# A new order of calls on all five engines of a two-layer gated-attention kernel, without the dummy products on TensorE

## The edit

All calls and their functions stay, except `keep_clock`, whose calls are all gone. The order of calls in the lists of TensorE, VectorE, ScalarE, GpSimd and SyncE is new from end to end. Nearly all free-standing waits on TensorE (those written between calls) are gone or stand elsewhere; SyncE has one new wait, on `k_done`, and lost two. In the first stage the two `multiply_head` products and `multiply_gate(1)` move from ahead of the second layer norm chunk and `project_z(0)` to behind `project_q(0)`. Cut to the first stage, the stage between the layers and the end of TensorE's list, and to the beginnings of the others:

```diff
@@ SyncE
-            load_group(1); load_group(2); load_group(3)
-            sp.wait_ge(q_zeroed, 2)
-            spread_first(0); spread_first(1); spread_q(1); load_group(4); spread_q(2); load_group(5); spread_q(3)
...
-            sp.wait_ge(zeroed, 2)
...
+            load_group(1); load_group(2); spread_first(0); load_group(3); spread_first(1); spread_q(1); load_group(4)
...
+            sp.wait_ge(k_done, 15)
...
@@ ScalarE
-            square_x(0); square_x(1); log_x(0); exp_x(0); log_x(1); exp_x(1); split_hi(0); copy_hi(0); split_hi(1)
-            gate_exp(0); square_x(2); gate_log(0); copy_hi(1); log_x(2); gate_exp(1); exp_x(2); gate_log(1); decay_exp_q(0)
...
+            log_x(0); exp_x(0); split_hi(0); copy_hi(0); log_x(1); exp_x(1); gate_exp(0); split_hi(1); gate_log(0)
+            copy_hi(1); copy_v(0); square_x(2); gate_exp(1); copy_v(1); gate_log(1); decay_exp_q(0); decay_exp_k(0)
...
@@ VectorE
-            center(0); prepare_norm(0); center(1); copy_gate_weight(0, pC); weights_hi(0); weights_lo(0); norm_x(0); norm_x(1)
-            split_lo(0); prepare_norm(1); copy_lo(0); center(2); split_lo(1); cap_gate(0); copy_lo(1); max_gate(0)
...
+            center(0); prepare_norm(0); center(1); copy_gate_weight(0, pC); norm_x(0); weights_hi(0); weights_lo(0)
+            split_lo(0); copy_lo(0); center(2); prepare_sums(0); norm_x(1); cap_gate(0); split_lo(1); max_gate(0)
...
@@ TensorE
-            pe.wait_ge(ones_ready, 1 + PG)
+            pe.wait_ge(ones_ready, 5)
             pe.wait_ge(x_in[0], DMA)
             mean_x(0)
             pe.wait_ge(x_in[1], DMA)
-            mean_x(1); var_x(0); multiply_gate(0, pC); var_x(1); multiply_head(0, pHead[0]); multiply_head(1, pHead[1])
-            pe.wait_ge(wraw_ready[0], 1)
-            keep_clock(2, pC); multiply_gate(1, pO); keep_clock(2, pC)
+            mean_x(1); var_x(0); multiply_gate(0, pC); var_x(1)
+            pe.wait_ge(xln_ready, 1)
             pe.wait_ge(x_in[2], DMA)
-            pe.wait_ge(xln_ready, 1)
-            mean_x(2); keep_clock(3, pC)
-            pe.wait_ge(w_ready[0], 1)
-            project_z(0); project_v(0)
+            mean_x(2); project_z(0)
             pe.wait_ge(xln_ready, 2)
-            project_k(0); var_x(2); project_q(0); keep_clock(3, pC); project_z(1)
-            pe.wait_ge(tri_ready[0], 1)
-            sum_gate(0, 0)
+            project_k(0); project_q(0); multiply_head(0, pHead[0]); project_v(0); multiply_head(1, pHead[1])
+            multiply_gate(1, pO); project_z(1); project_v(1); sum_gate(0, 0); var_x(2); project_z(2)
             pe.wait_ge(xln_ready, 3)
-            keep_clock(1, pA[:, 0])
...
-            mean_x(6); keep_clock(4, pA[:, 0]); var_x(5); var_x(6); attend0(7, 1)
-            pe.wait_ge(w_ready[1], 1)
+            mean_x(6); attend0(7, 0); var_x(6)
             pe.wait_ge(xln_ready, 7)
-            project_z(16)
-            pe.wait_ge(msln_ready, 7)
-            mean_square(7); keep_clock(1, pA[:, 1]); project_v(16); keep_clock(1, pA[:, 1]); project_k(16)
-            keep_clock(1, pA[:, 1]); project_z(17); project_q(16); keep_clock(3, pA[:, 1])
-            pe.wait_ge(tri_ready[1], 1)
+            project_z(16); attend0(7, 1); project_v(16); mean_square(7); project_z(17); project_k(16); project_v(17)
             pe.wait_ge(msln_ready, 8)
-            sum_gate(16, 8); project_v(17); head0(3); project_z(18); project_v(18)
+            sum_gate(16, 8); project_q(16); head0(3); project_z(18); project_v(18)
...
             pe.wait_ge(r_raw_ready, 15)
-            project_r(15, 24); mean_square(14); attend_late(15); head_late(5)
-            pe.wait_ge(msln_ready, 15)
-            mean_square(15)
-            pe.wait_ge(y_ready, 5)
-            residual_late(6)
+            project_r(15, 24); project_v(23); scores_late(15, 1); mean_square(14)
+            pe.wait_ge(v_ready, 2 * DMA)
+            residual_late(5); attend_late(15); head_late(5); mean_square(15); residual_late(6); head_late(6)
             pe.wait_ge(y_ready, 6)
-            residual_late(7); head_late(6); head_late(7); residual_late(8); head_late(8)
+            residual_late(7); residual_late(8); head_late(7); head_late(8)
```

More of the change, by code:

```diff
@@ new lines, in _ @@
+            log_x(2); gate_exp(2); exp_x(2); gate_log(2); copy_v(2); square_x(3); decay_exp_q(1); gate_exp(3)
+            decay_exp_k(1); gate_log(3); copy_v(3); decay_exp_q(2); decay_exp_k(2); split_hi(2); gate_exp(4); exp_r(0)
+            copy_r(0); gate_log(4); log_x(3); decay_exp_q(3); exp_x(3); copy_v(4); gate_exp(5); decay_exp_k(3)
+            gate_log(5); copy_v(5); decay_exp_q(4); decay_exp_k(4); split_hi(3); gate_exp(6); exp_r(1); gate_log(6)
+            square_o(0); sigmoid_log(0); copy_r(1); gate_exp(7); copy_v(6); gate_log(7); decay_exp_q(5); copy_v(7)
@@ new lines, in _ @@
+            decay_exp_k(5); log_ms(0); gate_exp(8); decay_exp_q(6); decay_exp_k(6); gate_log(8); square_o(1); exp_r(2)
+            copy_r(2); copy_v(8); gate_exp(9); decay_exp_q(7); decay_exp_k(7); gate_log(9); factor(0); decay_exp_q(8)
+            decay_exp_k(8); sigmoid_log(1); gate_exp(10); log_ms(1); gate_log(10); copy_v(9); exp_r(3); copy_r(3)
+            sigmoid_log(2); gate_exp(11); decay_exp_q(9); copy_v(10); gate_log(11); square_o(2); decay_exp_k(9)
+            factor(1); decay_exp_q(10); decay_exp_k(10); gate_exp(12); gate_log(12); sigmoid_log(3); exp_r(4); copy_r(4)
@@ new lines, in _ @@
+            copy_v(11); log_ms(2); decay_exp_q(11); decay_exp_k(11); gate_exp(13); factor(2); square_o(3); gate_log(13)
+            sigmoid_log(4); decay_exp_q(12); decay_exp_k(12); log_ms(3); copy_v(12); exp_r(5); copy_r(5); gate_exp(14)
+            copy_v(13); gate_log(14); square_o(4); factor(3); decay_exp_q(13); decay_exp_k(13); log_ms(4); gate_exp(15)
+            decay_exp_q(14); gate_log(15); square_o(5); decay_exp_k(14); copy_v(14); factor(4); sigmoid_log(5); exp_r(6)
+            copy_r(6); log_ms(5); factor(5); sigmoid_log(6); decay_exp_q(15); decay_exp_k(15); square_x(4); exp_r(7)
@@ new lines, in _ @@
+            log_x(4); exp_x(4); square_o(6); copy_r(7); split_hi(4); log_ms(6); factor(6); sigmoid_log(7)
+            last_sigmoid(7); square_x(5); copy_shared(); log_x(5); copy_v(15); square_x(6); exp_x(5); log_x(6); exp_x(6)
+            gate_exp(16); square_o(7); gate_log(16); copy_v(16); log_ms(7); gate_exp(17); factor(7); gate_log(17)
+            copy_v(17); decay_exp_q(16); decay_exp_k(16); gate_exp(18); split_hi(5); gate_log(18); decay_exp_q(17)
+            split_hi(6); square_x(7); decay_exp_k(17); gate_exp(19); log_x(7); exp_x(7); exp_r(8); copy_r(8)
@@ new lines, in _ @@
+            gate_log(19); square_o(8); decay_exp_q(18); split_hi(7); decay_exp_k(18); copy_hi(2); copy_v(18); exp_r(9)
+            copy_r(9); sigmoid_log(8); log_ms(8); gate_exp(20); decay_exp_q(19); gate_log(20); square_o(9)
+            decay_exp_k(19); copy_v(19); exp_r(10); copy_r(10); gate_exp(21); sigmoid_log(9); factor(8); decay_exp_q(20)
+            decay_exp_k(20); gate_log(21); log_ms(9); sigmoid_log(10); copy_v(20); square_o(10); exp_r(11); gate_exp(22)
+            copy_r(11); factor(9); gate_log(22); decay_exp_q(21); sigmoid_log(11); log_ms(10); decay_exp_k(21)
@@ new lines, in _ @@
+            gate_exp(23); exp_r(12); copy_r(12); square_o(11); factor(10); gate_log(23); decay_exp_q(22); log_ms(11)
+            sigmoid_log(12); decay_exp_k(22); square_o(12); copy_v(21); exp_r(13); log_ms(12); factor(11)
+            sigmoid_log(13); copy_r(13); square_o(13); decay_exp_q(23); decay_exp_k(23); keep_edges(); factor(12)
+            copy_v(22); exp_r(14); log_ms(13); copy_r(14); factor(13); square_o(14); sigmoid_log(14); exp_r(15)
+            copy_v(23); copy_r(15); log_ms(14); sigmoid_log(15); square_o(15); factor(14); last_sigmoid(15); log_ms(15)
@@ new lines, in _ @@
+            split_lo(0); copy_lo(0); center(2); prepare_sums(0); norm_x(1); cap_gate(0); split_lo(1); max_gate(0)
+            copy_lo(1); split_gate_hi(0); split_gate_lo(0); prepare_head(0, pHead[0]); cap_gate(1)
+            copy_gate_weight(1, pO); max_gate(1); prepare_head(1, pHead[1]); split_gate_hi(1); decay_q(0); decay_k(0)
+            cap_gate(2); center(3); max_gate(2); split_gate_hi(2); norm_x(2); decay_q(1); cap_gate(3); decay_k(1)
+            max_gate(3); split_gate_hi(3); decay_q(2); decay_k(2); split_lo(2); cap_gate(4); mask_scores(0, 0)
@@ new lines, in _ @@
+            max_gate(4); decay_q(3); split_gate_hi(4); norm_x(3); cap_exp_r(0); cap_gate(5); decay_k(3); max_gate(5)
+            mask_scores(0, 1); decay_k(4); cap_gate(6); split_lo(3); decay_q(4); max_gate(6); split_gate_hi(5)
+            mask_scores(1, 0); cap_gate(7); out_r(0); split_gate_hi(6); max_gate(7); decay_q(5); mask_scores(1, 1)
+            split_gate_hi(7); cap_gate(8); cap_exp_r(1); decay_k(5); max_gate(8); prepare_norm(1); decay_q(6)
```

(63 more changed lines are left out.)

123 lines of the change are left out of this document (16 added, 107 removed).

## The program it belongs to

```python
def _gla(x, Wq, Wk, Wv, Wg1, Wg2, Wr, gn, Wo):
    q = x @ Wq * Dk ** (-0.5)
    k = x @ Wk
    v = x @ Wv
    gk = log_sigmoid(x @ Wg1 @ Wg2) / 32.0
    gc = cumsum(gk, axis=2)                      # in chunks of 32
    q_i = q * exp(gc)
    k_i = k * exp(-gc)
    A = where(mask, einsum('ncthd,ncshd->nchts', q_i, k_i), 0.0)
    o = einsum('nchts,ncshd->ncthd', A, v)       # plus the state that earlier chunks left
    o = o / sqrt(mean(o * o, -1) + EPS) * gn
    r = x @ Wr
    return (o.reshape(N, L, H * Dv) * (r * sigmoid(r))) @ Wo

u = _ln4d(x, intra_gamma, intra_beta)
y = _deconv1d(_gla(_unfold(u), intra...), intra_ct_w, intra_ct_b) + x
u = _ln4d(y, inter_gamma, inter_beta)
return _deconv1d(_gla(_unfold(u), inter...), inter_ct_w, inter_ct_b) + y
```

## The kernel as it stood

| | us |
|---|---|
| median of 3 runs | 179.78 (179.13 to 181.68) |
| profiled execution, span of the slowest core (core 1) | 180.0 |
| spans of the eight cores | 175.2 to 180.0 |
| TensorE products busy | 164.6 (91%), 3178 instructions |
| VectorE busy | 147.9 (82%), 259 instructions |
| ScalarE busy | 139.1 (77%), 267 instructions |
| GpSimd busy | 46.7 (26%), 46 instructions |

### Its profile

The page is one execution under the profiler, slowest core; times in us unless marked ns, Lnnn a source line. Parts: engine busy times, 40 slices in busy tenths (PEclk is TensorE's granted clock), DMA queues, the critical chain, the costliest instruction groups (busy, mean ns, idle before and its releaser), DMA issues.

```text
span 180.0 us, 7667 instructions; the slowest of 8 cores (175.2 to 180.0 us)
## 1 busy us (share of the span) xinstructions
PE 164.6 (91%) x3178; PEld 118.7 (66%) x3178; DVE 147.9 (82%) x259; ACT 139.1 (77%) x267; POOL 46.7 (26%) x46
## 2 busy tenths in 40 slices
PE   2979978999989999999999999999899989999992
PEld 1548766878767677787465778755656676765661
DVE  5662698999999998999898849978989787757962
ACT  2274599998987978896796768998898995867580
POOL 6000004050524542225522200221152053122230
PEclk9995899999999999999999999999999996999999
DMA  6833253103341424210202022101110200000101
GB/s 133 215 125 113 37 96 69 39 13 67 50 91 27 88 46 83 52 36 4 60 0 62 7 47 51 20 7 26 29 31 5 33 4 4 4 7 4 61 22 44
DMA packets 27427, 8.60 MB, mean 48 GB/s; under 512 B 24512, under 2 KB 25504, under 8 KB 27392
## 3 DMA queue, kind: packets, MB, share of 16 engines
q1 hardware_dynamic: 26800, 7.41, 20.0%
q10 hardware_dynamic: 416, 0.35, 0.9%
q0 software_dynamic: 176, 0.35, 0.8%
HBM read 2.63 MB, written 0.52 MB: 18 GB/s over the span
## 4 chain that ended last, share of the span: by engine, by line
PE 56%; ACT 16%; issue 9%; DMA 7%; DVE 7%; POOL 1%; SPq 1%; DVEq 0%; ACTq 0%; POOLq 0%
PE pAO L940 7%; DMA Whead<-in_head 5%; PE pAO L1044 4%; PE pAO L997 4%; PE pQK L892 4%; PE pAO L959 3%; PE pQK L893 3%; PE pC L923 3%; ACT v L449 2%; PE pC L840 2%; PE pGV L876 2%; PE pAO L1017 2%; PE pC L924 2%; DMA Qbd<-QI 2%; PE pGV L877 2%
## 5 line engine op out<-in xcount | busy, mean ns | idle before, releaser
L381 POOL TENSOR_TENSOR gate_lo<-gate,gate_hi 128x512 f16<-128x512 f32 x22 | 26.3, 1194 | 92.9 <-DVE gate_hi L664 92.9
L391 POOL TENSOR_TENSOR og<-o_r,fac 128x512 f32<-128x512 f32 x14 | 17.9, 1276 | 34.0 <-ACT fac L526 18.6
L439 ACT ACTIVATE gexp<-pGV 128x512 f32<-128x512 f32 x24 | 14.4, 598 | 6.6 <-PE pGV L877 6.3
L714 DVE TENSOR_TENSOR AT<-pAO,CONST 128x1024 f32<-128x1024 f32 x16 | 19.3, 1215 | 0.0
L657 DVE SCALAR_TENSOR_TENSOR gate<-pGV,gln 128x512 f32<-128x512 f32 x24 | 16.5, 687 | 2.5 <-ACT gln L459 1.9
L721 DVE TENSOR_TENSOR AT<-pAO,CONST 128x1024 f32<-128x1024 f32 x12 | 14.7, 1221 | 3.8 <-PE pAO L997 3.7
L459 ACT ACTIVATE gln<-gcap 128x512 f32<-128x512 f32 x24 | 15.2, 635 | 2.3 <-DVE gcap L650 2.1
L940 PE MATMUL pAO<-Qbd,ki 128*64 128x128 f32 x256 | 16.2, 276 | 0.6 <-DMA Qbd<-QI 0.6
L892 PE MATMUL pQK<-F,Whi 128*128 128x512 f16 (+1 forms) x48 | 16.5, 346 | 0.2
L893 PE MATMUL pQK<-F,Wlo 128*128 128x512 f16 (+1 forms) x48 | 16.4, 343 | 0.0
L940 PEld LDWEIGHTS pAO<-Qbd,ki 128*64 128x64 f32 x256 | 13.8, 137 | 2.2 <-DMA Qbd<-QI 0.8
(11 more groups left out here) (161 smaller groups left out, 423.9 us busy)
## 6 DMA issues: line engine op xcount, KB each, us to landing
Qbd<-QI SPq DMA_DIRECT2D x28, 64.0 KB, 2.0
X<-in_x SPq DMA_DIRECT2D x4, 260.0 KB, 6.7
F<-U0hi SPq DMA_DIRECT2D x14, 64.0 KB, 2.5
F<-U0lo SPq DMA_DIRECT2D x14, 64.0 KB, 2.6
XRES<-in_xres SPq DMA_DIRECT2D x1, 512.0 KB, 3.4
F<-U SPq DMA_DIRECT2D x16, 32.0 KB, 2.1
F<-UL SPq DMA_DIRECT2D x12, 32.0 KB, 2.1
CONST<-in_const SPq DMA_DIRECT2D x1, 336.0 KB, 8.6
```

Source lines behind the costliest of these rows:

```text
L381: nc.gpsimd.tensor_tensor(gate_lo[kh % 2][:], gate[kh % 2][:], gate_hi[kh % 2][:], ALU.subtract).then_inc(gate_lo_ready, 1)
L391: nc.gpsimd.tensor_tensor(og[:, g % PG, :], o_r[g % 2][:], fac[:], ALU.mult).then_inc(og_ready, 1)
L714: nc.vector.tensor_tensor(to[:].rearrange("p (a w q) -> p a w q", w=2, q=OWN), pA[:, x, :].rearrange("p (a q) -> p a q", q=OWN).unsqueeze( ...
```

## Measured

New time over old: 1.048, so slower.

With the new order the kernel takes 187.08 us (median of 4 runs, 186.47 to 187.72) where the kernel before, in the same comparison, takes 179.45 us (178.29 to 181.68). The ratio is 1.048 with a 95% interval of 1.039 to 1.057: it is slower by 7.6 us as the medians stand, by about 8.5 us as the ratio has it. Medians of times are over all runs, while ratios and the spans of the middle core (the median of all cores' spans) go by the fast runs alone, as some executions of every kernel show a lower clock on one die and take longer. On the middle core the kernel before takes 174.7 us and the changed one 182.8.

A forecast was written before the change was run, and what follows sets the result against it. TensorE was taken to bound the kernel where not starved by dependences at a start or end. From 179.8 us, 3 for the start and 1.3 between the layers came off, giving 175.5 us, range 171.5 to 180.0.

The forecast's parts named there:

- the zero for the full stretches: In the full stretches and the tail, the new order may win or lose some tenths; counted as 0 us.
- gain for the dummy products between the layers: Between the layers, second-layer calls take the place of the dummies, about 3 us of TensorE; 1 to 1.5 us gained.
- The start: First stage: without dummies and other calls ahead, the first projection begins about 4 us earlier, 3 us of it kept.
- The strongest rival: Clock stays low over first halves and falls again between layers, about 2.5 us twice: 182 us; chance of slower 0.12.

## Review

### Why the prediction was wrong

The prediction was 175.5 us with a range of 171.5 to 180.0; the kernel took 187.08 us against 179.45. By the ratio of 1.048 that is about 8.5 us more.

**The step that failed is the zero for the full stretches.** The prediction held that TensorE bounds the long middle, that a new order can only close gaps there, and counted nothing for it. In the profiled executions the way from the first half's gate to the end of the program grew from 158.2 to 165.6 us (median of the cores). TensorE was full only because ScalarE and VectorE just kept up. In the new order VectorE's busy time rose from 147.9 to 154.7 us for the same 259 instructions, and TensorE, with 4.2 us less to do, waited 7.2 us for it in place of 1.9. The first gate was 1.76 us early, the gate of half 15 was 5.36 us late. The page before had the warning: ScalarE had 16% and VectorE 7% of the chain of work that ended last.

**The main cause is contention between GpSimd and VectorE.** The new order starts a GpSimd product just before a short VectorE instruction that works from SBUF to SBUF, and that instruction then ends only after GpSimd's. The cap of the gate took 0.42 us when it ran alone and 1.38 us beside GpSimd, fourteen calls of this and a few other kinds were held on core 4, and ScalarE waited 8.4 us for the cap in place of 2.1. With GpSimd's products cut to 16 columns in both kernels, VectorE's busy time was the same in both orders (145.8 us), and by the ratios the orders were 2.1% apart (181.27 us, 1.011, and 178.21 us, 0.990) in place of 4.8%. GpSimd's work thus accounts for about 4.8 us of the 8.5, with about 2 us of doubt either way. It is not that the other engines wait longer for GpSimd's results: only TensorE's weight loads do, 1.4 us in all before and 1.2 us after. The Trainium skill, "GPSIMD Engine Reference", section "8. Key points", says that GpSimd shares its SBUF interfaces with VectorE, with contention for VectorE instructions in a two-port mode or with two SBUF inputs. This case's traces agree: the cap and `fac_ln` (0.68 us alone, up to 1.36 us in the changed kernel) were held, while `gate`, which reads PSUM, stayed at 0.68. Nine waits on GpSimd that let the held call go first gave back only 1.0% (185.72 us), because another VectorE instruction, `fac_ln`, was held in their place (915 ns instead of 777) and TensorE's products waited 2.6 us for GpSimd's later results.

**The second cause is the place where TensorE's instructions arrive late.** The prediction counted 1 to 1.5 us of gain for the dummy products between the layers, and the earlier start for those of the first stage. With nothing but the 25 dummy calls taken out, the kernel before took 183.79 us, 2.3% more. With 25 tiny products put in their place at the program's start, where TensorE waits for x, it took 177.06 us, 0.8% less than before. The dummies' work was thus worth removing, about 1.4 us by the ratio, but their 98 instructions also fixed where in the program TensorE's stream of instructions runs dry. Without them the stalls rose from at most 1.1 to between 4.2 and 6.6 us on a core, most of them behind 125 us, in runs of 64 short products, and 187 or 188 instructions behind a multiple of 256. The Trainium skill, "Runtime: NRT & Kernel Launch", section "🔬 Instruction fetch mechanics", says that the stream is refilled in blocks of 256 instructions, the next page fetched while the current one runs. The packets of 16,384 bytes (25 of them, 0.41 MB) and the spacing of the stalls agree. It also says that the fetch is hidden behind the issue of instructions; here it is not, the stalls of 0.8 to 1.7 us are in the trace, and the measurement decides. In the changed kernel the stalls of this kind come to 2.0 to 3.5 us on a core, against 0 to 0.7 in the kernel before. Tiny products at its start brought the middle core (the median of the cores' spans over the runs) from 182.8 to 179.5 us, but the slowest core only 0.9% (185.21 us), which the intervals do not separate from nothing: three of the eight cores still had a stall of 1.65 or 2.19 us.

**Together the two are nearly the whole of the loss behind the start.** With GpSimd's products cut to 16 columns, and 112 instructions that hold only satisfied waits put ahead of TensorE's first product so that the stalls moved out of the short products, the new order took 155.1 us from the first gate to the end of the program in the profiled execution, and the old order with the same cut of GpSimd 155.9 (medians of the cores, one execution each). The old order still had its dummy products there, worth about 1.4 us, so about 0.6 us of the loss may be the order's own, by that estimate.

**The start was right in kind and too large.** The first projection was expected 4 us earlier and 3 us kept; it came 2.3 us earlier in the median of the eight cores (14.12 us for 16.42), and the first gate 1.76 us earlier. The 4 us were read from one core, the slowest of the kernel before, whose first projection began at 19.05 us, within 6.8 us of half clock (13.0 to 19.8 us). The dummies' part of this is the whole of it: with only the dummies out, the first gate came at 17.26 us, with the new order at 17.22.

**The strongest rival saw a lower clock rightly and its cause wrongly.** It put the danger in a clock that stays low without the dummies, at 182 us, and read the half clock of the first stage as coming while TensorE waited; TensorE was busy 8.72 us of the 10 from 10 to 20 us there. The clock was lower: the mean clock of the middle core over the runs was 0.972 in the changed kernel and 0.990 before, and at the start the clock fell to half (1.2 GHz) on all eight cores, before on four. But with only the dummies out, that fall came on three cores, so it goes with the new order and not with the dummies. It is also not what cost the time. With GpSimd cut and the instructions put ahead, all eight cores still had the fall at the start, and the way behind the first gate was as short as in the old order. At equal mean clock (0.977 to 0.983) the changed kernel's cores took 181.7 us and those of the kernel before 177.1, so about 4.6 of the 8.1 us between the middle cores stand without any difference of clock. The second fall came at 129.9 to 139.3 us on six cores in place of 144.8 to 149.5 on seven. In the changed kernel it began 0 to 1.7 us after one of the long stalls, but with tiny products in place of the dummies core 1 had it at 143 us with no stall over 0.4 us ahead, and core 6 had a stall of 0.74 us there and no fall, so the runs do not show that a stall is what brings it.

**What stays open.** How much of the two causes' price is the lower clock that comes with them was not measured by itself. No run shows why the fall at the start comes on every core in the new order, nor why the stalls stand at 187 or 188 and not at the block's edge itself. Tokens that TensorE waited 2.1 us for at 48 us on core 4 have no run of their own either.

### What to carry to other kernels

Before calling an engine the bound, ask what its feeders do when their calls change places: list which GpSimd work runs beside which short SBUF-to-SBUF work of VectorE, and put calls that read PSUM beside GpSimd (`gate`, `ki` and the masks kept their 0.68 and 1.22 us there). After any change of TensorE's list, compare the stalls within runs of short products and their places modulo 256 instructions; a few tiny products in an early wait show whether a slowdown is the change or only the place of the block edges. Read a gain at the start from the median core and not from the slowest, and compare clocks over many runs and not over one profile of each kernel.

### What the runs showed that was not expected

- Taking out 98 instructions made a kernel 2.3% slower (183.79 us), and the loss stood 90 us and more behind the place of most of them; 99 other instructions at the start turned it into 0.8% faster (177.06 us).
- A satisfied wait on TensorE is not free when there are many: 98 instructions that hold only waits put the first product from 3.65 to 11.72 us, and 112 put it to 13.23 us, so one costs about 108 ns (an estimate, 1.51 us for 14 more). Fifty records of 32 x 32 products took 2.87 us.
- The held VectorE call is not the only one that suffers: GpSimd's own instruction took 1.54 us beside the cap and 1.16 us apart from it.
